# Graph stage of a graph and expert layer: kept blocks of the count matrix fetched as they are and turned on TensorE

**Profile.** How to read it: one execution, slowest core, us unless ns; L and a number is a source line. 1 busy time by engine, 2 the same in 40 slices (tenths; PEclk the granted TensorE clock), 3 DMA queues, 4 the chain that set the end, 5 groups by cost and what they waited for, 6 DMA issues and landing times. The chain is left out here.

```text
span 1279.1 us, 19183 instructions
## 1 busy us (share of the span) xinstructions
PE 1120.2 (88%) x7080; PEld 766.5 (60%) x7080; DVE 790.8 (62%) x1414; ACT 653.6 (51%) x800; POOL 192.0 (15%) x185
## 2 busy tenths in 40 slices
PE   5893668888889999999995999999993599999995
PEld 3562345555566666666654455555552588888884
DVE  5986999999888888787656444343326633333331
ACT  3462999888787777777642454545442011111110
POOL 3456010100000000000000000000000244444421
PEclk9996999999999999999998999999996799999998
DMA  9233597676555555445523356554232275555510
GB/s 278 76 116 99 156 281 200 159 195 159 137 136 101 133 127 118 103 91 106 102 46 113 128 187 204 190 190 173 109 131 83 81 296 190 178 174 174 179 70 14
DMA packets 253177, 184.94 MB, mean 145 GB/s; under 512 B 154131, under 2 KB 236820, under 8 KB 252960
## 3 DMA queue, kind: packets, MB, share of 16 engines
q1 hardware_dynamic: 192160, 98.40, 28.6%
q0 software_dynamic: 11984, 46.72, 10.8%
q10 hardware_dynamic: 48944, 38.60, 9.9%
HBM read 64.82 MB, written 82.84 MB: 115 GB/s over the span
## 5 line engine op out<-in xcount | busy, mean ns | idle before, releaser
L783 ACT CAST counts<-win_ps 128x980 f16<-128x980 f32 (+1 forms) x311 | 294.7, 979 | 79.7 <-PE win_ps L864 76.8
L864 PE MATMUL win_ps<-col_hot,src_hot 128*128 128x245 f16 x1258 | 193.7, 278 | 37.6 <-ACT counts L783 25.4
L1553 PE MATMUL down<-wd,HT 128*128 x896 | 203.8, 381 | 0.0
L681 DVE TENSOR_TENSOR col_hot<-cols,codes 128x1960 f16<-128x1960 f16 x164 | 192.7, 1175 | 0.0
L1392 PE MATMUL r_up<-r_xT,w 128*128 128x512 f32 (+1 forms) x416 | 185.9, 572 | 0.0
L1553 PEld LDWEIGHTS down<-wd,HT 128*128 128x128 f32 x896 | 167.1, 192 | 20.5
L875 PE MATMUL dst_ps<-counts,v1p 128*128 128x384 f16 (+1 forms) x914 | 176.5, 316 | 0.6 <-DVE counts L696 0.6
L864 PEld LDWEIGHTS win_ps<-col_hot,src_hot 128*128 128x128 f16 x1258 | 113.9, 99 | 105.1 <-issue 28.1
L1530 ACT COPY HT<-e_tps 128x512 f32<-128x512 f32 x56 | 32.8, 585 | 253.9 <-PE e_tps L1541 253.9
L797 ACT COPY turned_back<-win_ps 128x1536 f16<-128x1536 f16 (+3 forms) x108 | 137.7, 1275 | 45.1 <-PE win_ps L891 43.3
L915 PE MATMUL src_ps<-turned_back,v1p 128*128 128x512 f16 (+3 forms) x600 | 156.7, 366 | 0.7 <-DVE sumT L705 0.6
(11 more groups left out here) (196 smaller groups left out, 1167.2 us busy)
## 6 DMA issues: line engine op xcount, KB each, us to landing
rows<-r_work SPq DMA_DIRECT2D x24, 1024.0 KB, 4.0
wd<-in_Wd SPq DMA_DIRECT2D x8, 1024.0 KB, 7.2
X<-in_x SPq DMA_DIRECT2D x12, 512.0 KB, 8.9
residual<-X SPq DMA_DIRECT2D x12, 512.0 KB, 2.9
rows<-r_work SPq DMA_DIRECT2D x9, 512.0 KB, 3.4
kept<-counts ACTq DMA_DIRECT2D x1, 4416.0 KB, 15.4
kept<-counts ACTq DMA_DIRECT2D x1, 4128.0 KB, 15.9
r_work<-residual SPq DMA_DIRECT2D x8, 512.0 KB, 5.0
```

Source lines behind the costliest of these rows:

```text
L681: nc.vector.tensor_tensor(col_hot[:, s, :, :, :], cols[:, :, :].unsqueeze(1).to_broadcast([P, BATCH // PAIR, WCOL, PAIR]), each(1, WCOL), ...
L783: last = nc.scalar.copy(counts[:, band % 2, :, at:at + full * WIN].rearrange("p h (w r) -> p h w r", r=WIN), win_ps[:, n % 2, 0:full, 0:WC ...
L864: last = nc.tensor.matmul(win_ps[:, n % 2, w, 0:WCOL], src_hot[:, b % HOTS, pair, :, half], col_hot[:, b % HOTS, pair, :, half], start=Tru ...
L1553: last = nc.tensor.matmul(down[:, n % 3, 0:D], HT[:, n % 3, j, :], wd[:, j, ds(e * D, D)], start=(j == 0), stop=(j == KH - 1))
```

**Starting point.**

| | before |
|---|---|
| median of 3 runs | 1281.62 us (1279.94 to 1282.54) |
| profiled execution, its own time | 1280.89 us |
| its span | 1279.1 us |
| TensorE matmul busy | 1120.2 us (88%) |
| TensorE weight load busy | 766.5 us (60%) |
| VectorE busy | 790.8 us (62%) |
| ScalarE busy | 653.6 us (51%) |
| DMA | 184.94 MB in 253177 packets |

**Computes.**

```python
verts_w0 = verts @ w0_w.T + w0_b            # 6250 nodes, 256 features
verts_w1 = verts @ w1_w.T + w1_b            # 128 features
src = jnp.concatenate([edges[:, 1], edges[:, 0]])
dst = jnp.concatenate([edges[:, 0], edges[:, 1]])
neighbor_sums = jax.ops.segment_sum(verts_w1[src], dst, num_segments=verts.shape[0])
...
x = x + graph_layer(layernorm(x))           # edges (src, dst)
x = x + experts(layernorm(x))               # 8 experts, 1024 hidden features
```

**Change tried.** The fetch of a block is a plain DMA that leaves it as it was kept. TensorE turns it into a half of the PSUM ring, as an item of its own, three pieces ahead of the block's first use; VectorE adds straight from that half. A block has six pieces in place of five, three fetch buffers in place of four, and the add of the diagonal goes ahead of the adds of blocks in its batch. Waits for ring halves and for ScalarE's reads are renumbered to suit.

```diff
-FETCHED = 4
+FETCHED = 3
-PIECES = 5
+PIECES = 6
+FETCH_PIECE = 3
+def turned_by(piece):
+    c, which = piece // PIECES, piece % PIECES
+    if which == 0:
+        return ([("fetched", c)] if c == BLOCKS_TO[BLOCKS[c][0]] else []) + [("block", c)]
+    return [("fetched", c + 1)] if which == FETCH_PIECE and c + 1 < BLOCKS_TO[BLOCKS[c][0] + 1] else []
...
+def read_items(n):
+    return sum(what[0] != "fetched" for what, m in ITEMS.items() if m <= n)
...
-        turned = sb("turned", [P, FETCHED, BLOCK, BN], f16)
+        fetched = sb("fetched", [P, FETCHED, CT, BLOCK, P], f16)
...
                         if c >= FETCHED:
-                            sp.wait_ge(added, c - FETCHED + 1)
+                            sp.wait_ge(item_ok, ITEMS["fetched", c - FETCHED] + 1)
...
-                        sp.dma_start_transpose(turned[:, c % FETCHED, 0:n, 0:wide],
-                                               kept[band * BN:band * BN + wide, t * P:(t + n) * P]).then_inc(turned_in[c % FETCHED], 16)
+                        sp.dma_start(fetched[:, c % FETCHED, 0:tiles_in(band), 0:n, :].rearrange("p k t l -> p k (t l)"),
+                                     kept[band * BN:band * BN + wide, t * P:(t + n) * P].rearrange("(k p) n -> p k n", p=P)
+                                     ).then_inc(fetched_in[c % FETCHED], 16)
...
                         dve.wait_ge(item_read, counted_items(band))
-                        dve.wait_ge(turned_in[c % FETCHED], (c // FETCHED + 1) * 16)
+                        dve.wait_ge(item_ok, ITEMS["fetched", c] + 1)
                         v = counts[:, band % 2, t:t + n, 0:wide]
-                        nc.vector.tensor_tensor(v, v, turned[:, c % FETCHED, 0:n, 0:wide], ALU.add).then_inc(added, 1)
+                        nc.vector.tensor_tensor(v, v, halves(ITEMS["fetched", c])[:, 0:BLOCK * BN].rearrange(
+                            "p (t n) -> p t n", t=BLOCK)[:, 0:n, 0:wide], ALU.add).then_inc(added, 1)
...
+                            if band >= 0 and i == min(DIAG_USED // BATCH_Q, n - 2):
+                                add_diagonal(band)
                             while c < ADDED_BY[BATCHES_TO[band + 1] + i]:
                                 add(c)
                                 behind(c)
                                 c += 1
-                            if band >= 0 and i == min(DIAG_USED // BATCH_Q, n - 2):
-                                add_diagonal(band)
...
                     def free(n):
                         if n >= 2:
-                            pe.wait_ge(item_read, n - 1)
+                            what = ITEM_OF[n - 2]
+                            if what[0] == "fetched":
+                                pe.wait_ge(added, what[1] + 1)
+                            else:
+                                pe.wait_ge(item_read, read_items(n - 2))
...
+                    def turn_fetched(c):
+                        band, t, n = BLOCKS[c]
+                        at = ITEMS["fetched", c]
+                        pe.wait_ge(fetched_in[c % FETCHED], (c // FETCHED + 1) * 16)
+                        free(at)
+                        to = halves(at)[:, 0:BLOCK * BN].rearrange("p (t n) -> p t n", t=BLOCK)
+                        for u in range(n):
+                            for k in range(tiles_in(band)):
+                                last = nc.tensor.transpose(to[:, u, k * P:(k + 1) * P], fetched[:, c % FETCHED, k, u, :], ident_h[:, :])
+                        last.then_inc(item_ok, 1)
...
-                            if which == 0:
-                                turn_block(c)
-                            if which in (1, 3) and c >= LAG_BACK:
-                                to_sources(c - LAG_BACK, which // 3)
+                            for what, n in turned_by(c * PIECES + which):
+                                if what == "block":
+                                    turn_block(n)
+                                else:
+                                    turn_fetched(n)
+                            if which in (1, 4) and c >= LAG_BACK:
+                                to_sources(c - LAG_BACK, which // 4)
...
-                            if which == 4 and count > half:
+                            if which == 5 and count > half:
```

More of the change, by code:

```diff
@@ L103, in number_items @@
     for band in range(-1, BANDS):
-        c, to = (BLOCKS_TO[band], BLOCKS_TO[band + 1]) if band >= 0 else (0, 0)
+        piece, to = (PIECES * BLOCKS_TO[band], PIECES * BLOCKS_TO[band + 1]) if band >= 0 else (0, 0)
         n = quads_in(band + 1) if band + 1 < BANDS else 0
@@ L114, in number_items @@
                 item("diagonal", band)
[L115 to L120, removed]
+            while band >= 0 and piece - PIECES * BLOCKS_TO[band] < pieces_upto(band, i):
+                for what in turned_by(piece):
+                    item(*what)
+                piece += 1
+        while piece < to:
+            for what in turned_by(piece):
+                item(*what)
+            piece += 1
     return numbers
@@ L131 @@
 ITEMS = number_items()
+ITEM_OF = list(ITEMS)
 ADDED_BY = added_by()
@@ L140, in code_item @@
     return ITEMS["codes", q]
+def read_items(n):
+    return sum(what[0] != "fetched" for what, m in ITEMS.items() if m <= n)
 def counted_items(band):
-    return ITEMS["quad", band, quads_in(band) - 1] + 1
+    return read_items(ITEMS["quad", band, quads_in(band) - 1])
 def batch_item(b):
@@ L600, in graph @@
         edge_in = [sem(f"edge_in{s}") for s in range(RING)]
-        turned_in = [sem(f"turned_in{s}") for s in range(FETCHED)]
+        fetched_in = [sem(f"fetched_in{s}") for s in range(FETCHED)]
         kept_out = [sem("kept_out0"), sem("kept_out1")]
@@ L607, in graph @@
         end_own, count_ok, total_ok, more_ok = sem("end_own"), sem("count_ok"), sem("total_ok"), sem("more_ok")
-        used = [*turned_in, *kept_out, code_own, code_ok, hot_ok, item_ok, item_read,
+        used = [*fetched_in, *kept_out, code_own, code_ok, hot_ok, item_ok, item_read,
                 added, diag_added, src_ok, src_added, dst_ok, dst_added, end_own, count_ok, total_ok, more_ok]
@@ L672, in hot @@
                         if i == 0:
-                            dve.wait_ge(item_read, code_item(at_tile(band)) + 1)
+                            dve.wait_ge(item_read, read_items(code_item(at_tile(band))))
                         def each(row, n):
@@ L687, in add @@
                         dve.wait_ge(item_read, counted_items(band))
-                        dve.wait_ge(turned_in[c % FETCHED], (c // FETCHED + 1) * 16)
+                        dve.wait_ge(item_ok, ITEMS["fetched", c] + 1)
                         v = counts[:, band % 2, t:t + n, 0:wide]
-                        nc.vector.tensor_tensor(v, v, turned[:, c % FETCHED, 0:n, 0:wide], ALU.add).then_inc(added, 1)
+                        nc.vector.tensor_tensor(v, v, halves(ITEMS["fetched", c])[:, 0:BLOCK * BN].rearrange(
+                            "p (t n) -> p t n", t=BLOCK)[:, 0:n, 0:wide], ALU.add).then_inc(added, 1)
                     def add_diagonal(band):
                         nt = tiles_in(band)
-                        dve.wait_ge(item_read, ITEMS["diagonal", band] + 1)
+                        dve.wait_ge(item_read, read_items(ITEMS["diagonal", band]))
                         v = counts[:, band % 2, band * CT:band * CT + nt, 0:nt * P]
@@ L799, in read_block, with read_turned @@
                                        ).then_inc(item_read, 1)
+                    def read_turned(piece):
+                        for what, c in turned_by(piece):
+                            if what == "block":
+                                read_block(c)
                     def read_diagonal(band):
@@ L829, in _ @@
                                 read_diagonal(band)
[L830 to L835, removed]
+                            while band >= 0 and piece - PIECES * BLOCKS_TO[band] < pieces_upto(band, i):
+                                read_turned(piece)
+                                piece += 1
+                        while piece < to:
+                            read_turned(piece)
+                            piece += 1
                         if n:
@@ L909, in to_sources @@
                         if half == 0:
-                            pe.wait_ge(item_read, ITEMS["block", c] + 1)
+                            pe.wait_ge(item_read, read_items(ITEMS["block", c]))
                             if c >= 2:
@@ L973, in _ @@
                     pe.wait_ge(count_ok, 1)
-                    pe.wait_ge(item_read, len(ITEMS))
+                    pe.wait_ge(item_read, read_items(len(ITEMS)))
                     nc.tensor.matmul(win_ps[:, 0, 0, 0:1], ones[:, :], edges["taken"][:, :], start=True, stop=True).then_inc(total_ok, 1)
```

**Forecast.** It took TensorE as nearly out of slack where the change acts, VectorE as fuller earlier. Transposes and some 20 us of PSUM adds made 80 us, lost run-ahead 25: 1282 + 80 + 25, about 1387 us, range 1345 to 1430.

**Outcome.** The edit cost 8.9% of the run time.

| | before | after |
|---|---|---|
| median | 1280.78 us (4 runs, 1279.12 to 1282.54) | 1394.82 us (4 runs, 1393.92 to 1396.06) |
| ratio, 95% interval | | 1.0891 [1.0871, 1.091] |
| profiled execution, its own time | 1280.89 us | 1395.66 us |
| its span | 1279.1 us | 1393.9 us |
| last matmul of the graph stage starts | 689.8 us | 804.7 us |

The change made the kernel 114 us slower. All of it lies in the graph stage: its last matmul starts 114.9 us later, and the spans differ by 114.8 us. The work that was added is 1128 transposes. VectorE's busy time grew by 2 us only.

A forecast was written before the change was run, and what follows sets the result against it.

The forecast's parts named there:

- TensorE is nearly full where the change acts, and nobody waits for the transposing fetch: TensorE busy 48.03 and 48.60 of 50 us from 400 and 600; VectorE's adds idled 10.5 us, almost wholly for ScalarE.
- The fear on the other side: Graph stage: transposing fetches press through DMA, transposes fit weight-load shadow, PSUM add keeps 0.95 us; near 1275 us; faster 0.02.
- The transposes cost 68 us, 60 where TensorE is full: TensorE: 1128 more transposes, 0.72 us a full block, 94 such blocks make 68 us; about 60 blocks where TensorE is full.
- VectorE's add from PSUM takes 1.8 us in place of 0.95, worth 80 us of VectorE and some 20 of the whole: VectorE's add of fetched blocks: 0.85 us more on 94 blocks, setting the pace in the first half, some 20 us.
- VectorE's run-ahead is lost: VectorE can't add a block before TensorE turns it, some 2 us before use; 0.2 to 0.3 us on 94 blocks, 25 us.
- The two halves of the ring "now also wait for VectorE": PSUM ring: its two halves also wait for VectorE; named within the 25 us run-ahead term, without its own size.

**Why the prediction was right in direction and size, and where a step failed.**

The time, 1394.8 us against a predicted 1387 within 1345 to 1430, came out as forecast, slower. The sum was right partly by luck: one term was wrong, another was too small, and the extra place in the ring, which costs by itself about as much as all the transposes, had been named only in passing and for the wrong reason.

The main cause of the 114 us is that TensorE has to take the turning in, as one item more per block in the ring of two PSUM halves and as 1128 transposes (81.6 us together), and that VectorE's add then has to wait for it (38.2 us). Starting from the changed kernel with all turning taken out (1272.4 us, 8.4 under the kernel before), one item per block in that ring, holding a single transpose that nobody reads, took it to 1332.3 us (+59.9); the other transposes to 1354.0 (+21.7); making VectorE's add wait for them to 1392.2 (+38.2); letting it read PSUM and hold the half to the change itself (+2.6, which is within the noise).

How the 81.6 us split depends on the order. With no item added, the transposes cost 54.6 us (the kernel before with every block's transposes issued twice: 1333.3 us), and the kernel with both stands 20.7 us above that one. So neither the place nor the work can be called the larger; each alone is worth 55 to 60 us, and the second adds some 21. (The 20.7 us is net of the 8 us or so that the plain fetch and the new places gave back.) The traces fit this: with one transpose in the item the quads' matmuls waited 40.0 us for ScalarE's copies and the granted clock between 200 and 300 us was 0.93; with all twelve it was 24.4 us and 1.00, so the transposes filled time in which TensorE stood. Up to some 10 of the 59.9 us (an estimate from three windows, 0.93, 0.98 and 0.97 against 1.00) came through the clock and not through the waits themselves. The wait of the add without the item wasn't tried.

Step by step:

- **TensorE is nearly full where the change acts, and nobody waits for the transposing fetch.** Right. With the fetch made plain and everything else of the turning gone the kernel gained 0.7% only, and which of the plain fetch, the six pieces and the diagonal's place brought that stays open. The fear on the other side, that the transposing DMA pressed on the whole stage, shows in no more than that 0.7%, though the DMA share between 400 and 450 us fell from 0.50 to 0.39 in that kernel.
- **The transposes cost 68 us, 60 where TensorE is full.** Near: 54.6 us by themselves, where I had 60. The Trainium skill, Perfetto Trace Analysis, section Identifying the Most-Contended Engine, says that matmul busy time is no good measure of how near TensorE is to its limit. The trace agrees: between 600 and 650 us TensorE looked 48.60 us busy both in the kernel before, with 402 matmul records, and in the one that turned every block twice, with 463.
- **VectorE's add from PSUM takes 1.8 us in place of 0.95, worth 80 us of VectorE and some 20 of the whole.** Wrong, and the failed step. It carried the 1.04 ns a column of a float32 sum from PSUM over to a float16 add. Measured is 954 ns for 1536 columns and 422 for 512, so 0.52 ns a column, as from SBUF (953, 418). The Trainium skill, VectorE: DVE Perf Modes, has both answers: its table in The perf-mode tier table puts `tensor_tensor` with any PSUM operand at 1x, and Why PSUM operands drop a tier allows PSUM the 2x mode that packs two 16-bit values, and 1x for float32 alone. The measurement decides for the second.
- **VectorE's run-ahead is lost.** Right, and sized at 25 us where a single wait, that of the add for the turning, measured 38.2 us. VectorE stood 170.9 us for the turning, its one-hot work was held back by TensorE 2.9 us in place of 15.5, and weight loads that waited for one-hots grew from 16.1 to 35.3 us.
- **The two halves of the ring "now also wait for VectorE".** The ring was the right place and VectorE the wrong holder: that hold and the read from PSUM together measured 2.6 us, within the noise. What costs is that there is one item more between the others, so that each comes sooner on the one two before it, which ScalarE takes 0.98 us (a quad) or 1.44 us (a block) to empty. The prediction had no term for it. In the order in which the prediction adds, work first, it is the 20.7 us between the kernel with the transposes alone (1333.3 us) and the one that has the item too (1354.0), and it stood in, by luck, for the 20 us of the PSUM add that never came.

Moving one item didn't cure the wait. Turning each band's first block earlier, right after the next band's first quad, cut what the blocks' transposes waited for the adds from 43.5 to 6.7 us and left the time at 1395.6 us; the diagonal's transposes waited 15.0 us for adds instead, and the granted clock was lower (0.944 to 0.958 against 0.961 to 0.966), so how much of a gain the clock hid stays open.

The Trainium skill, Perfetto Trace Analysis, section Optimization Strategy, says that the same gap repeating on an engine that should be saturated can mean that SBUF or PSUM is too small for the next tile. The trace agrees: with an item of one transpose TensorE's weight loads stood 0.34 and 0.45 us before it in two cycles that follow each other, both times until 0.11 us after ScalarE had emptied the half. That more halves would cure it was not tried.

**What to carry to other kernels.**

When a step is moved from a DMA to an engine whose results pass through a shared ring of two buffers, count the places in the ring as well as the engine's time. Here the place alone cost 60 us and the work in it 22 more; taken in the other order, the work cost 55 and the place 21 more. Measure the two apart: issue the new work without a place of its own, and take the place with next to no work in it; do not add such prices from different starting points. And look for how far each engine runs ahead: an add that used to wait for a DMA done long before now stood right behind the busiest engine, which cost 38 us although no instruction got longer.

**What the runs showed of the hardware.**

VectorE's float16 `tensor_tensor` with one operand in PSUM runs as fast as with both in SBUF: 954 against 953 ns at 1536 columns, 422 against 418 at 512. 1128 more 128-column transposes, in groups of up to twelve next to other TensorE work, cost the kernel 48 ns each (54.6 us) at a granted clock of 0.959 over the profiled execution. With one transpose in the extra item the granted clock was 0.93 between 200 and 300 us (matmuls busy 79.33 of 100 us), without that item 1.00 (85.37 of 100); no run sets the clock apart from the waits.
